# An audio tower on eight cores: second-layer values projected clip by clip beside zero blocks, P times V in 32 bits, Q and K stacked by batches

## What was changed

- `cv` goes by pairs. For each pair a bank of 128 x 384 gets, for each clip, heads of one parity in partitions 0 to 63 and heads of the other parity in partitions 64 to 127; two matmuls with zero weights (`none`) write the blocks in between. It is 34 matmuls per pair (32 of 96 columns), 272 in all, in place of 8 per tile of 192 columns, 48 in all. One ScalarE copy per pair puts the result as float32 in `v2`. `v2s`, `cvl`, the store to `v_scratch`, the loads from it and the DMAs that cleared `v2`, `p2T` and `o2` are gone.
- `pv` is 12 float32 matmuls of 34 columns per pair in place of 18 float16 ones of 68; `p2T` has one float32 copy (`p2h`), and `p2l` is gone. The copies and multiplications behind it (`onc`, `onp`, `on`) are one instruction in place of two.
- The columns of Q and K are computed, stored and loaded by the batches' own bounds (184, 276, 276) in place of the groups' (256, 256, 224), the DRAM layout gives each dimension of a batch one run of 24 heads x columns, and a batch waits for its own stores alone. The stack takes 64 partitions, with every fourth row cleared once by two DMAs.
- The orders of all engines, the PSUM banks and the places and counts of `busy` are new. `busy_early` calls are 11, 12 and 5 in place of 5, 6 and 4.

```diff
-            def place_v2(a):
-                ...
-                for b in range(2):
-                    for odd in range(2):
-                        by_key = bass.AP(v_scratch.tensor, ...)
-                        sp.dma_start(v2[SLOT * odd:SLOT * odd + V_ROWS, a, b, odd, 0:n]..., by_key).then_inc(s_v2[a], 16)
             def stack(a, i, part, heads):
-                n = PT * len(BATCHES[a])
-                by_dim = scratch.rearrange("(d w) r n -> d w r n", d=HD)[:, heads, part, PT * BATCHES[a][0]:PT * BATCHES[a][0] + n]
-                rows = slice(SLOT * (a % 2) + i, SLOT * (a % 2) + 3 * HD, 3)
-                sp.dma_start(qk3[rows, a // 2, heads, 0:n], by_dim).then_inc(s_q3[a], 16)
+                n = BATCH_COLS[a][1] - BATCH_COLS[a][0]
+                width = n * (heads.stop - heads.start)
+                rows = slice(SLOT * (a % 2) + i, SLOT * (a % 2) + SPREAD * HD, SPREAD)
+                sp.dma_start(stacked(a)[rows, heads, :].rearrange("p h n -> p (h n)"),
+                             in_scratch(a, part, n * heads.start, [[2 * HEADS * n, HD], [1, width]])).then_inc(s_q3[a], 16)
             def stack_h(a):
-                for g in range(a + 1):
-                    sp.wait_ge(s_qkw[0][g], 16)
+                sp.wait_ge(s_qkw[0][a], 16)
 ...
+            clear_fourth_rows()
             qkw_h(0)
             qkw_l(0)
             stack_h(0)
             stack_l(0)
-            v2w(0)
             qkw_h(1)
             qkw_l(1)
-            place_v2(0)
             stack_h(1)
+            stack_l(1)
             qkw_h(2)
-            stack_l(1)
             qkw_l(2)
             stack_h(2)
-            v2w(1)
-            v2w(2)
             stack_l(2)
-            place_v2(1)
             store(0)
-            place_v2(2)
 ...
-            def cv(t):
-                ...
-                dst = bank("cv", t)[0:n, 0:D]
-                deep_product(dst, lambda i: x2T[:, i, tile_cols(t)], lambda i: w_v2[:, i, :], True, False)
-                split_product(dst, [adT[:, part, tile_cols(t)] for part in range(2)],
-                              [w_lora[:, part, 2 * D:3 * D] for part in range(2)], False, True).then_inc(p_cv, 1)
+            def cv(p):
+                ...
+                blocks = bank("cv", p)[:, 0:2 * D].rearrange("p (b s e) -> p b s e", b=2, s=2)
+                for s in range(2):
+                    rows = slice(SLOT * s, SLOT * (s + 1))
+                    mm(blocks[rows, :, 1 - s, :], none[:], w_lora[:, 0, 0:D].rearrange("p (b e) -> p b e", b=2), start=True, stop=True)
+                for b in range(2):
+                    cols = slice(PT * p + NT * b, PT * p + NT * b + SLOT)
+                    terms = [(x2T[:, tokens, cols], w_v2[:, weights, :]) for tokens, weights in ((0, 0), (0, 1), (1, 0), (2, 2), (3, 2))]
+                    terms += [(adT[:, tokens, cols], w_lora[:, weights, 2 * D:3 * D]) for tokens, weights in ((0, 0), (0, 1), (1, 0))]
+                    for n, (tokens, weights) in enumerate(terms):
+                        for s in range(2):
+                            last = mm(blocks[SLOT * s:SLOT * (s + 1), b, s, :], tokens, weights[:, D // 2 * s:D // 2 * (s + 1)],
+                                      start=n == 0, stop=n == len(terms) - 1)
+                last.then_inc(p_cv, 1)
 ...
             def pv(p):
-                for j in range(HEADS // 2):
-                    last = split_product(dst[:, :, 2 * j:2 * j + 2, :], [p2T[:, p % 2, part, j, :] for part in range(2)],
-                                         [v2[:, a, :, :, p - BATCHES[a][0], j, part, :] for part in range(2)], True, True)
+                for j in range(HALF_HEADS):
+                    for b, wide in enumerate((SLOT, NT)):
+                        last = mm(pv_heads(p)[SLOT * b:SLOT * b + wide, :, j, :], p2T[:, p % 2, j, SLOT * b:SLOT * b + wide],
+                                  v2[:, p, b, :, j, :], start=True, stop=True)
 ...
             cv(0)
             cv(1)
+            qk1(1, 1)
+            qk1(1, 2)
             at(1)
             ga(2)
+            qk1(2, 0)
             qk2(1, 0)
             qk2(1, 1)
-            qk1(2, 0)
             qk2(1, 2)
             cv(2)
+            cv(3)
             qk1(2, 1)
-            cv(3)
             qk1(2, 2)
+            at(2)
+            cv(4)
             s_(0)
-            busy("at", 2, 3)
-            at(2)
-            s_(1)
+            cv(5)
+            cv(6)
             qk2(2, 0)
             qk2(2, 1)
             qk2(2, 2)
 ...
```

More of the change, by code:

```diff
@@ L53 @@
 HALF_HEADS = HEADS // 2
+SPREAD = 4
 N_EXP, RANK = 8, 16
@@ L71 @@
 PMAX = max(len(pairs) for pairs in BATCHES)
+BATCH_COLS = [(PT * pairs[0], PT * (pairs[-1] + 1)) for pairs in BATCHES]
 HT = PMAX * PT
-V_ROWS = 48
-V_RUN = HEADS // 2 * 2 * (HD + 1)
 ZEROS = 918
+FOURTH = 828
 WARM = 12
@@ L478, in load_late, with clear_fourth_rows, in_scratch @@
                 sp.dma_start(late[:], late_in).then_inc(s_late, 16)
[L480 to L496, removed]
+            def clear_fourth_rows():
+                sp.wait_ge(p_tok, NTILE)
+                for first in (0, SLOT):
+                    rows = slice(first + SPREAD - 1, first + SPREAD * HD, SPREAD)
+                    to = qk3_flat[rows].bitcast(F32).rearrange("p (r c) -> p r c", c=FOURTH)
+                    sp.dma_start(to, bass.AP(zeros_in.tensor, zeros_in.offset, [[0, HD], [0, to.shape[1]], [1, FOURTH]])).then_inc(s_q3z, 16)
+            def in_scratch(a, part, first, pattern):
+                return bass.AP(scratch.tensor, scratch.offset + 2 * D * (part * TOK + BATCH_COLS[a][0]) + first, pattern)
             def qkw_part(g, part):
-                by_chunk = scratch.rearrange("(c p) r n -> p c r n", p=P)
-                sp.dma_start(by_chunk[:, :, part, group_cols(g)], qk[:, part, :, group_cols(g)]).then_inc(s_qkw[part][g], 16)
+                a, b = BATCH_COLS[g]
+                n = b - a
+                sp.dma_start(in_scratch(g, part, 0, [[n, P], [P * n, 3], [1, n]]), qk[:, part, :, a:b]).then_inc(s_qkw[part][g], 16)
             def qkw_h(g):
@@ L525, in stack_l @@
             def stack_l(a):
-                for g in range(a + 1):
-                    sp.wait_ge(s_qkw[1][g], 16)
+                sp.wait_ge(s_qkw[1][a], 16)
                 stack(a, 1, 1, slice(HEADS, 2 * HEADS))
                 stack(a, 2, 1, slice(0, HEADS))
[L531 to L539, removed]
-            def place_v2(a):
[L543 to L546, removed]
-                for b in range(2):
-                    for odd in range(2):
-                        by_key = bass.AP(v_scratch.tensor, v_scratch.offset + (PT * BATCHES[a][0] + NT * b) * 2 * V_RUN + V_RUN * odd,
-                                         [[2 * V_RUN, V_ROWS], [PT * 2 * V_RUN, n], [1, V_RUN]])
-                        sp.dma_start(v2[SLOT * odd:SLOT * odd + V_ROWS, a, b, odd, 0:n].rearrange("p a h l e -> p a (h l e)"),
-                                     by_key).then_inc(s_v2[a], 16)
             def store(t):
@@ L648, in x2_pad, with none_, p2T_pads @@
                 nc.gpsimd.memset(x2T[:, :, TOK:], 0.0).then_inc(s_x2z, 1)
+                nc.gpsimd.memset(adT[:, :, TOK:], 0.0).then_inc(s_x2z, 1)
             def v2_sums():
-                nc.gpsimd.memset(v2s[:, :, :, :, 0, HD:HD + 1], 1.0).then_inc(s_v2c, 1)
-                nc.gpsimd.memset(v2s[:, :, :, :, 1, HD:HD + 1], 0.0).then_inc(s_v2c, 1)
+                pool.wait_ge(s_wl, PARTS)
+                nc.gpsimd.memset(v2[:, :, :, :, :, HD:HD + 1], 0.0).then_inc(s_v2c, 1)
+                pool.wait_ge(s_v2c, 1)
+                nc.gpsimd.memset(v2[0:SLOT, :, :, 0, :, HD:HD + 1], 1.0).then_inc(s_v2c, 1)
+                nc.gpsimd.memset(v2[SLOT:P, :, :, 1, :, HD:HD + 1], 1.0).then_inc(s_v2c, 1)
+                pool.wait_ge(s_v2c, 3)
+            def none_():
+                nc.gpsimd.memset(none[:], 0.0).then_inc(s_none, 1)
+            def p2T_pads():
+                lows_done(pool, 1)
+                nc.gpsimd.memset(p2T[:, :, :, NT:SLOT], 1.0).then_inc(s_p2tz, 1)
             def clear_p2():
@@ L683, in onp @@
                 pool.wait_ge(s_rc, p + 1)
-                if p == 0:
-                    pool.wait_ge(s_o2z, 16)
-                for b in range(2):
-                    rows = slice(SLOT * b, SLOT * b + NT)
-                    nc.gpsimd.tensor_tensor(o2[rows, p, :].rearrange("p (h e) -> p h e", h=HEADS), pvs[rows, p % 2],
-                                            rc[rows, p, :].unsqueeze(2).to_broadcast([NT, HEADS, HD]), ALU.mult).then_inc(s_o2p, 1)
-                    pool.wait_ge(s_o2p, 2 * p + b + 1)
+                nc.gpsimd.tensor_tensor(o2_heads(p), pvs[0:ROWS, p % 2], sums(p).unsqueeze(3).to_broadcast([ROWS, 2, HALF_HEADS, HD]),
+                                        ALU.mult).then_inc(s_o2p, 1)
             def h2b_(t):
@@ L699, in _ @@
             identity()
-            masks()
+            p1_pads()
             ones()
             x2_pad()
+            masks()
```

(340 more changed lines are left out.)

192 lines of the change are left out of this document (66 added, 126 removed), and 26 rows, old and new, of the table RING.

## What the kernel has to compute

```python
h = patches(x) @ W_tok.T + b_tok                       # (128 clips, 46 tokens, 192)
h = h + causal_attention(layernorm(h))                 # one head of 192, within a clip
y = layernorm(h)                                       # the second layer, 12 heads of 16
logits = y @ W_gate.T + b_gate;  top-2 of 8 experts -> dispatch
qkv = y @ W_qkv.T + b_qkv + sum_e dispatch_e * 2 * (y @ A_e.T) @ B_e.T
attn = softmax(q @ k.T * 16**-0.5)                     # per clip and head, 46 x 46
h = h + (attn @ v) @ W_proj.T + b_proj
```

## The kernel as it stood

| what | value |
|---|---|
| median of 3 executions | 113.2 us (111.82 to 117.27) |
| profiled execution | 111.55 us, span 109.6 us on the slowest core (107.1 to 109.6 over the cores) |
| PE busy | 93.6 us (85%), 1078 matmuls |
| DVE busy | 74.8 us (68%), 203 instructions |
| ACT busy | 59.8 us (55%), 149 instructions |
| POOL busy | 30.6 us (28%) |
| DMA | 12961 packets, 16.10 MB; 9748 packets under 2 KB |
| PE busy in 76.0 to 95.0 us | 12.7 of 19.0 us, granted clock 0.89, 0.82 and 0.71 in three stretches |
| PE busy in 50.0 to 76.0 us | 23.9 of 26.0 us, granted clock 1.00 |
| PE busy in 95.0 to 103.0 us | 8.0 of 8.0 us, granted clock 0.83 |
| chain that ended last | PE 51%, DMA 23%, DVE 8%, SyncE's queue 8%, ACT 5% |

### Profiler output for the unedited kernel

How to read it: one execution, slowest core, us unless ns; L and a number is a source line. 1 busy time by engine, 2 the same in 40 slices (tenths; PEclk the granted TensorE clock), 3 DMA queues, 4 the chain that set the end, 5 groups by cost and what they waited for, 6 DMA issues and landing times.

```text
span 109.6 us, 2867 instructions; the slowest of 8 cores (107.1 to 109.6 us)
## 1 busy us (share of the span) xinstructions
PE 93.6 (85%) x1078; PEld 82.6 (75%) x1078; DVE 74.8 (68%) x203; ACT 59.8 (55%) x149; POOL 30.6 (28%) x77
## 2 busy tenths in 40 slices
PE   4965999899999999999989999598199509999991
PEld 4954998798989887889868989597187508998750
DVE  0055874798897968787898889895085606868931
ACT  4407830999687538795378353495135402498220
POOL 6930144074540221756185000000700000064000
PEclk9999999999999999999999999999976995569996
DMA  2989999999999446000004385269679847200121
GB/s 62 314 203 297 318 336 331 329 343 312 394 300 173 149 147 138 0 0 3 0 6 136 65 122 165 51 88 158 157 103 187 96 35 126 54 0 0 42 72 63
DMA packets 12961, 16.10 MB, mean 147 GB/s; under 512 B 4434, under 2 KB 9748, under 8 KB 12820
## 3 DMA queue, kind: packets, MB, share of 16 engines
q1 hardware_dynamic: 12948, 15.92, 56.9%
HBM read 13.62 MB, written 2.30 MB: 145 GB/s over the span
## 4 chain that ended last, share of the span: by engine, by line
PE 51%; DMA 23%; DVE 8%; SPq 8%; ACT 5%; issue 3%; POOL 1%; ACTq 0%; DVEq 0%; POOLq 0%
PE ps L1378 10%; DMA xs<-qk_scratch 7%; PE ps L1370 6%; DMA v<-w_tok_in 6%; PE ps L1371 6%; PE ps L1372 6%; DMA v_scratch<-v2s 5%; DMA qk_scratch<-qk 5%; PE ps L1611 4%; SPq L516 4%; PE ps L1580 3%; PE ps L1390 2%; PE ps L1568 2%; DVE xs L1015 2%; PE ps L1424 2%
## 5 line engine op out<-in xcount | busy, mean ns | idle before, releaser
L1370 PE MATMUL ps<-w_tok,xs 128*128 128x192 f16 (+1 forms) x66 | 16.3, 247 | 3.2 <-DVE xs L1015 2.2
L734 ACT ACTIVATE raw<-ps 46x192 f32<-46x192 f32 (+3 forms) x34 | 10.8, 356 | 12.2 <-PE ps L1604 7.4
L1372 PE MATMUL ps<-w_tok,xs 128*128 128x192 f16 (+1 forms) x66 | 16.2, 246 | 0.0
L1371 PE MATMUL ps<-w_tok,xs 128*128 128x192 f16 (+1 forms) x66 | 16.2, 246 | 0.0
L688 POOL TENSOR_TENSOR o<-raw,rc 46x192 f32<-46x192 f32 x10 | 5.1, 506 | 37.1 <-DVE rc L1201 36.6
L1015 DVE TENSOR_TENSOR xs<-raw,xs 128x512 f16<-128x512 f32 (+2 forms) x18 | 10.6, 622 | 5.8 <-ACT xs L734 5.8
L799 ACT ACTIVATE xn<-h,nb,rs 128x192 f32<-128x192 f32 (+3 forms) x24 | 10.5, 486 | 1.4 <-POOL nb L673 1.4
L1568 PE MATMUL ps<-xs 48*46 48x46 f16 (+1 forms) x192 | 4.8, 197 | 7.4 <-DMA xs<-qk_scratch 6.3
L1568 PEld LDWEIGHTS ps<-xs 48*64 48x64 f16 (+1 forms) x192 | 4.2, 114 | 8.7 <-DMA xs<-qk_scratch 6.8
L1181 DVE TENSOR_REDUCE mx<-ps 110x12 f32<-110x552 f32 x8 | 5.7, 729 | 7.1 <-PE ps L1568 7.0
L734 ACT ACTIVATE xs<-raw 128x512 f16<-128x512 f32 (+1 forms) x18 | 10.2, 605 | 0.5 <-DMA raw<-x 0.3
(11 more groups left out here) (147 smaller groups left out, 261.8 us busy)
## 6 DMA issues: line engine op xcount, KB each, us to landing
raw<-x SPq DMA_DIRECT2D x3, 768.0 KB, 13.5
v<-zeros_in SPq DMA_DIRECT2D x1, 1836.0 KB, 22.3
raw<-x SPq DMA_DIRECT2D x6, 256.0 KB, 8.3
late<-late_in SPq DMA_DIRECT2D x1, 1294.5 KB, 19.6
v<-w_tok_in SPq DMA_DIRECT2D x3, 384.0 KB, 6.9
xs<-qk_scratch SPq DMA_DIRECT2D x8, 103.5 KB, 4.5
early<-early_in SPq DMA_DIRECT2D x1, 800.0 KB, 10.1
o<-zeros_in SPq DMA_DIRECT2D x1, 768.0 KB, 27.0
```

Source lines behind the costliest of these rows:

```text
L734: return nc.scalar.activation(out_, in_, ACT.Copy, scale=scale)
L1370: mm(dst, stat[0], mov[0], start=start, stop=False)
L1371: mm(dst, stat[0], mov[1], start=False, stop=False)
L1372: return mm(dst, stat[1], mov[0], start=False, stop=stop)
```

## A guess before measuring

The last batch of Q and K was taken to set the end: 7 us saved in its transfers plus 4 behind its arrival, less 4.5 for V's matmuls, gave 6.5 us, so 106.7 us from 113.2, range 102.5 to 111.5.

## On the chip

New time over old: 1.048, so slower.

With the change the kernel takes 118.37 us (median of 4, 117.21 to 123.72) against 112.74 us (4 executions of the kernel before): slower by 4.8%, ratio 1.048 with a 95% interval of 1.028 to 1.068. The prediction was 106.7 us, faster.

What follows compares the result with a forecast made beforehand.

Steps and rivals of the forecast that it cites:

- The first layer's new order: In the first layer, finishing all tiles before the second layer starts was priced at nothing.
- 3 to 4 us for the store, 1 for issuing and 4 to 5 for the loads, 7 us saved: Last batch of Q and K, from store start to TensorE's start on pair 5: about 9.5 us in place of 16.8.
- Behind the arrival, 4 us saved: Of 19.3 us after the last loads, 4 saved: three P times V products move ahead, P's second split leaves the path.
- TensorE's work for V, 7.3 us more: Ahead of the last Q and K, 238 matmuls take 10 us against 2.7; counted as 4.5 after dropped filler and waits.
- The way to a slower time: TensorE limits from 55 to 85 us, V's 7.3 plus some 3 us, tail products 6 us: about 118; slower 0.06.

## Afterwards

### Why the prediction was wrong

The main cause of the slower time is the new start. VectorE's first steps in the new order and 28 filler calls (matmuls whose result nobody uses) in place of 15, set alone into the kernel before, made it 4.6% slower (119.06 against 111.92 us, ratio 1.046); taken out of the changed kernel they brought it from 118.37 to 111.48 us. The second cause is a store. The new layout writes Q and K to DRAM in rows of 368 and 552 bytes side by side, and a store of 552-byte rows landed in 6.1 us where the old one of 512-byte rows took 2.9 (medians over the cores). With all new parts in the old orders the kernel was level with the one before (ratio 0.996); with V's part alone it was 0.962. So V's gain of 4% pays for the slow stores, and the start is the loss: 0.996 times 1.046 is 1.042, and 1.048 was measured.

Point by point:

- **"The first layer's new order, which finishes all tiles before the second layer starts, I price at nothing."** This step failed, by what it left out. The start of that layer was new too: its fillers went up from 15 calls to 28, and VectorE's first steps were reordered; the sum had no term for either. The trace of the change has fillers on the chain with 4.00, 2.71 and 1.14 us, behind 4.37 us in which TensorE waited for VectorE. In the trace before, fillers and products run without a gap from 11.2 to 19 us, so what is put there delays all that follows. Finishing all tiles first did cost nothing that shows: with the start put back the first store was still 3.8 us later than before (61.51 against 57.67), and the median of 111.48 us was no worse than the 112.64 of the kernel before beside it.
- **3 to 4 us for the store, 1 for issuing and 4 to 5 for the loads, 7 us saved.** The term for the store was mis-sized: 6.1 us. The five loads take SyncE 2.94 us to issue, which I put at 1. The loads took 3.4 us as a median over the cores, better than forecast. Together the last batch of Q and K took 11.3 us from its store to its last landing, in place of 16.8, so 5.5 us were saved there. Only 2.0 of them reached TensorE. The prediction let the last batch set the end; in the changed kernel TensorE had waited 4.79 us for the batch before it, whose store took 6.93 us, and then worked without a gap past the last batch's arrival. With rows padded to multiples of 64 bytes the store landed in 2.85 us and the kernel with all new parts in the old orders took 108.13 us (ratio 0.960). That is no better than V's part alone with the old Q and K transfers (0.962), in whose chain no transfer stands behind the start: with V's transfers gone, those of Q and K were no longer what the end waited for.
- **Behind the arrival, 4 us saved.** From the last landing to the end it was 20.3 us in place of 19.3, so nothing was saved by that count; from the last batch's first scores to the end it was 2.5 us less. The splitting of P on VectorE (0.73 us per pair) is gone, but the 32-bit product is dearer for TensorE than the 18 float16 matmuls before it, which the prediction took as equal. Before, at full clock, the products of two pairs start 0.64 us apart:
```profile
75.06 0.20 PE L1370 MATMUL ps<-v,raw 128*128 128x68 f16 x1 [0.23 <-issue]
...
75.70 0.19 PE L1370 MATMUL ps<-v,raw 128*128 128x68 f16 x1
```
  With the change, at full clock, two pairs take 1.70 us, or 0.83 each from start to start (12 matmuls, each counted twice in this view):
```profile
96.17 1.70 PE L1549 MATMUL ps<-v,raw 128*64 128x34 f32 x48
```
- **TensorE's work for V, 7.3 us more.** Too dear by half. I took a matmul of 96 columns as 0.042 us. The 32 of a pair took 0.68 us in the chain of the kernel with V's part alone, 0.021 us each:
```profile
62.19 0.68 PE ps L1493 x32
```
  With 0.20 us for the two zero matmuls, seven pairs are 6.2 us, 3.5 more than the 2.7 before. Each product comes as two matmuls of 64 output partitions, one for 0 to 63 and one for 64 to 127, and the two cost no more than one of them would by columns. The Trainium skill says this in "TensorE: Matmul & The Clock Gate", section "Why this matters for your kernels": matmuls whose outputs lie in distinct column groups run side by side. By that rule, the trace agrees.
- **The way to a slower time** named 118 us, and 118.37 was measured, but by other terms: it had 7.3 us of V matmuls on the path and 32-bit products at twice the cost, and the traces show about half the one and 1.3 times in place of twice for the other. A matching number is no confirmation.

What is shown: the start, by a run each way; V's part against the Q and K part, by two kernels in the same orders; the padding, by time and landing. What was not tried: the changed kernel with start and padding both mended, and runs that part the row's start, its end and its length. Padding also moved the rows on the chip to multiples of 64 bytes, so the side of the transfer on which it helps is not settled either.

### What to carry to other kernels

Give every changed count of fillers and every changed order ahead of a gap-free stretch of the critical engine a term of its own; here 13 more filler calls and a few swapped VectorE steps at the start cost more than the whole rework of V gained. When a store's layout changes, look at each row's bytes and start: padding rows by 8 or 12 columns to a multiple of 64 bytes was worth 4 us of 112. When one commit changes several things, run the parts in the old order first, since the gain of one part and the loss of another can add to a ratio of 0.996. Here V's part alone was the better change: it took the transfers off the path, and no version of the new Q and K part added to that.

### What the runs showed of the hardware

- **Stores to DRAM in odd rows.** In kernels with the same orders and the rows side by side in DRAM, 384 rows of 552 bytes landed in 5.75 us (median over the cores) and 384 padded rows of 576 bytes in 2.85; rows of 368 bytes in 3.8, of 384 bytes in 2.15. In the old layout, where all rows of the first batch start on a multiple of 64 bytes from the tensor's start, those of 368 bytes landed in 2.65. The Trainium skill, "DMA: Bandwidth & Descriptors", section "Specifications", names 512 bytes as the size below which a transfer is read, changed and written back. The rows of 384 bytes are below it and were quick, and the rows of 552 are above it and were slow, so that size alone does not sort these runs. The multiple of 64 bytes sorts them as far as stores in the same place are compared: the 448-byte rows of the kernel with V's part alone, also multiples of 64, took 3.25 and 5.05 us for the last two stores (medians over the cores), and the padded rows of 576 bytes 2.95 and 4.8 there.
- **The clock and waiting.** TensorE was busy for 1.54 of the 6 us before 88 us in the changed kernel, waiting for the loads of a batch, and the granted clock of the next stretch was 0.53, near its lower level of 1.2 GHz:
```profile
82.00:88.00 6.00, 1.54 (x60) 1.32 (x54) 1.60 (x3) 1.78 (x5) 0.51 (x1) 0.98 0.77 177
88.00:95.00 7.00, 6.67 (x96) 6.03 (x97) 2.88 (x5) 2.32 (x6) 0.18 (x1) 0.53 0.36 93
```
  With V's part alone, where TensorE never waits that long after the start, it was 1.00 in every stretch from 57 to 103 us. So a late store is paid for twice, in the wait and in the work behind it (six transposes took 1.10 us right after it and 0.72 at full clock).
- **Fillers at the lower clock.** In the changed kernel eleven filler calls took 4.20 us soon after a wait of 4.37 us, at a granted clock of 0.59, and twelve took 2.87 us later, at 1.00; here fillers queued behind a wait did not shorten it and were themselves slow.
